# Two transfers per slot on a queue, one-hots of phase B on ScalarE, half a bias and a scaled table in a four-layer graph network

### What does this kernel compute?

```python
h = jnp.maximum(_layernorm(x, axis=-1), 0.0)
x = x + sage2(h)                    # twice: relu(h @ W_self + (segment_sum(h[src], dst) / max(deg, 1)) @ W_neigh + b)
h = jnp.maximum(_layernorm(x, axis=-1), 0.0)
x = x + segment_sum(h[dst], src)    # edges reversed
h = jnp.maximum(_layernorm(x, axis=-1), 0.0)
x = x + relu(sum_r segment_sum((h[src] @ W[r]) * (type == r), dst) + h @ W_loop.T)
h = jnp.maximum(_layernorm(x, axis=-1), 0.0)
x = x + segment_sum(h[src] * w[:, None], dst)
```

### What does the change do?

Six things are changed.

- `BY_ACT` gets B: there ScalarE makes `place`, and L861 leaves VectorE.
- The stores: `by_scalar` is true for A, B and C. There the first store stays on ScalarE. E's store goes to SyncE, two slots ahead, behind the fetch, and C's `store_normed` goes to SyncE behind the fetch of xb. SyncE then has two transfers per slot in B, C and E and one in A; D keeps three.
- `edge_scale` is divided: ScalarE writes max(row, 0) into `far`, right behind its Square and after waiting for it (semaphore `edge_clipped`), and VectorE multiplies the group's part of the table `hot`, 128 x 32, by the reciprocal. L901 leaves VectorE.
- In A the two pairs of product matmuls come first, and the bias matmul behind them covers only the half of the columns that isn't zero, 256 of 512.
- In D, turn and evacuate are seven slots ahead, not six.
- `land`, the waits for the last stores at a phase's end, follow the stores to their queues.

```diff
--- before.py
+++ after.py
@@ -24,7 +24,7 @@
 PC = 16
 NP = NB * BLK // (128 * PC)
 FREED = 1024
-BY_ACT = ("C", "E",)
+BY_ACT = ("B", "C", "E",)
 FAR = 1.0e6
 EPS = 1e-5
 ROUND = float(3 << 22)
@@ -554,8 +554,8 @@
         taken, primed = sem(q("slot_taken")), sem(q("primed"))
         gathered, landed = S("gathered"), sem(q("landed"))
         if edge_norm:
-            edge_total, edge_centred, edge_squared, edge_varied, edge_rooted, edge_inverse, edge_scaled = (
-                sem(q(n)) for n in ("edge_total", "edge_centred", "edge_squared", "edge_varied", "edge_rooted", "edge_inverse", "edge_scaled"))
+            edge_total, edge_centred, edge_squared, edge_clipped, edge_varied, edge_rooted, edge_inverse, edge_scaled = (
+                sem(q(n)) for n in ("edge_total", "edge_centred", "edge_squared", "edge_clipped", "edge_varied", "edge_rooted", "edge_inverse", "edge_scaled"))
         if degrees:
             clamped, inverse = S("clamped"), S("inverse")
         if relational:
@@ -564,6 +564,7 @@
         block = ctx.enter_context(nc.Block())
         lead = LEAD
         norm_lead = 2 if relational else 1
+        by_scalar = tag in ("A", "B", "C")
         n_out = 2 if bias else int(x_to is not None) + int(h_to is not None)
 
         def view(t):
@@ -657,9 +658,11 @@
             own_ahead, x_ahead = lead if relational else 5, 8 if chained else norm_lead + 3
             steps(sp, [*([(fetch_block(h_of, hb, own_in, turn_out if relational else whole, relational), own_ahead)] if own else []),
                        *([(fetch_block(x_of, xb, x_in, summed if chained else mixed, chained), x_ahead)] if x_of else []),
-                       *([(store(sp), 0)] if relational else [])])
-            if relational:
-                land(sp, stored, n_out, 0)
+                       *([(store(sp), 2 if chained else 0)] if not by_scalar else []), *([(store_normed(sp), 0)] if norm else [])])
+            if not by_scalar:
+                land(sp, stored, n_out, 2 if chained else 0)
+            if norm:
+                land(sp, h_stored, 1, 0)
             if own:
                 land(sp, own_in, 1, own_ahead)
             if x_of:
@@ -716,10 +719,11 @@
                 until(pe, turn_out[u], r + 1)
                 v, c = before(u, r, 2)
                 until(pe, mixed[v], c)
-                nc.tensor.matmul(ps_mix[u % 2][:, :], keepers["ones3"][:, :], keepers[bias][:, :], start=True, stop=False, skip_group_check=True)
                 for j in range(2):
-                    mm = nc.tensor.matmul(ps_mix[u % 2][:, j * 256:(j + 1) * 256], turned[:, u % 2, j, :],
-                                          keepers[weights][:, :, :, :].rearrange("p c s d -> p (c s d)"), start=False, stop=(j == 1), skip_group_check=True)
+                    nc.tensor.matmul(ps_mix[u % 2][:, j * 256:(j + 1) * 256], turned[:, u % 2, j, :],
+                                     keepers[weights][:, :, :, :].rearrange("p c s d -> p (c s d)"), start=(j == 0), stop=False, skip_group_check=True)
+                mm = nc.tensor.matmul(ps_mix[u % 2][:, :].rearrange("p (c s d) -> p c s d", s=2, d=D)[:, :, 1, :], keepers["ones3"][:, :],
+                                      keepers[bias][:, :].rearrange("p (c s d) -> p c s d", s=2, d=D)[:, :, 1, :], start=False, stop=True, skip_group_check=True)
                 mm.then_inc(product_made[u], 1)
 
 
@@ -743,7 +747,7 @@
                 mm.then_inc(messages, 1)
 
             if relational:
-                steps(pe, [(transpose, 13, "pair"), (front, 5), (multiply, 12, "pair"), (turn, 6)])
+                steps(pe, [(transpose, 13, "pair"), (front, 5), (multiply, 12, "pair"), (turn, 7)])
             elif bias:
                 steps(pe, [(product, 1), (turn, 2), (front, 5)])
             else:
@@ -790,7 +794,11 @@
                 until(act, edge_centred, g + 1)
                 act.sem_inc(taken, 1)
                 until(act, edge_varied, g)
-                nc.scalar.activation(edge_sq[:, :, :], far[:, bass.ds(g * G + 1, G), 0:D], ACT.Square).then_inc(edge_squared, 1)
+                rows = far[:, bass.ds(g * G + 1, G), 0:D]
+                nc.scalar.activation(edge_sq[:, :, :], rows, ACT.Square).then_inc(edge_squared, 1)
+                until(act, edge_squared, g + 1)
+                act.sem_inc(taken, 1)
+                nc.scalar.activation(rows, rows, ACT.Relu).then_inc(edge_clipped, 1)
 
             def edge_root(g):
                 until(act, edge_varied, g + 1)
@@ -812,21 +820,15 @@
 
             of_edges = [(edge_squares, 14, "group"), (edge_root, 11, "group")] if edge_norm else []
             if relational:
-                steps(act, [(kinds_evacuate, 13, "pair"), (evacuate, 6), (receive, 12, "pair"), *([(placing, 7)] if by_act else [])])
+                steps(act, [(kinds_evacuate, 13, "pair"), (evacuate, 7), (receive, 12, "pair"), *([(placing, 7)] if by_act else [])])
             elif norm:
-                steps(act, [(root, 1), (squares, 2), (placing, 7), *of_edges, (store(act), 2), (store_normed(act), 0)])
+                steps(act, [(root, 1), (squares, 2), (placing, 7), *of_edges, (store(act), 2)])
             elif bias:
                 steps(act, [(activate, 1), (evacuate, 2), *([(placing, 7)] if by_act else []), (store(act), 0)])
-            elif sage:
-                steps(act, [*([(placing, 7)] if by_act else []), (store(act), 0)])
             else:
-                steps(act, [(placing, 7), *of_edges, (store(act), 2)])
-            if chained:
-                land(act, stored, 1, 2)
-                if norm:
-                    land(act, h_stored, 1, 0)
-            elif not relational:
-                land(act, stored, n_out, 0)
+                steps(act, [*([(placing, 7)] if by_act else []), *of_edges, *([(store(act), 0)] if by_scalar else [])])
+            if by_scalar:
+                land(act, stored, n_out if not norm else 1, 2 if chained else 0)
 
         @block.vector
         def _(dve):
@@ -897,9 +899,10 @@
 
             def edge_scale(g):
                 until(dve, edge_inverse, g + 1)
-                rows = far[:, bass.ds(g * G + 1, G), 0:D]
-                v.scalar_tensor_tensor(out=rows, in0=rows, scalar=0.0, in1=edge_st[:, 0, 3, :].unsqueeze(2).to_broadcast([128, G, D]),
-                                       op0=ALU.max, op1=ALU.mult).then_inc(edge_scaled, 1)
+                dve.sem_inc(taken, 1)
+                until(dve, edge_clipped, g + 1)
+                picks = hot[:, bass.ds(g * G + 1, G), :]
+                v.tensor_tensor(picks, picks, edge_st[:, 0, 3, :].unsqueeze(2).to_broadcast([128, G, C]), ALU.mult).then_inc(edge_scaled, 1)
                 if isinstance(g, int) and g == NG - 1:
                     dve.wait_ge(edge_scaled, NG)
                     dve.sem_inc(edge_scaled, FREED)
```

### What did one profiled run look like?

One profiled execution on the slowest core, in us unless ns is written; L12 is line 12 of the kernel. 1 busy time (PEld: TensorE's weight loads), 2 busy tenths in 40 slices (PEclk: granted clock), 3 DMA queues, 4 the chain that ended last, 5 costly groups with the idle time before them and its releaser, 6 DMA issues. The chain is left out here.

```text
span 4762.2 us, 96046 instructions
## 1 busy us (share of the span) xinstructions
PE 3403.8 (71%) x16137; PEld 2469.3 (52%) x16137; DVE 3514.3 (74%) x9598; ACT 1459.8 (31%) x3623; POOL 3077.8 (65%) x2754
## 2 busy tenths in 40 slices
PE   4888888812999994555545656565899999657777
PEld 3444444411777773333334444443788888545556
DVE  6888888832999986877877888886677777556665
ACT  1222222200333220000005555554333333156666
POOL 2777777777777707888837777300888881077772
PEclk9777777755999997988888898988999999979999
DMA  1222222201555544555543444333344443334444
GB/s 41 90 94 85 91 93 85 85 11 44 159 159 159 160 136 116 147 142 143 145 122 105 125 126 124 111 103 100 99 126 124 126 125 109 101 92 123 121 121 116
DMA packets 536419, 533.48 MB, mean 112 GB/s; under 512 B 107794, under 2 KB 485906, under 8 KB 536340
## 3 DMA queue, kind: packets, MB, share of 16 engines
q1 hardware_dynamic: 255284, 252.16, 17.6%
q10 hardware_dynamic: 193248, 214.52, 12.8%
q0 software_dynamic: 87808, 66.01, 8.0%
HBM read 288.61 MB, written 243.70 MB: 112 GB/s over the span
## 5 line engine op out<-in xcount | busy, mean ns | idle before, releaser
L672 POOL DMA_INDIRECT far<-X,edges x784 | 836.2, 1067 | 509.2 <-POOLq L48 270.8
L672 POOL DMA_INDIRECT far<-Y,edges x784 | 919.5, 1173 | 357.3 <-issue 227.1
L672 POOL DMA_INDIRECT far<-H,edges x392 | 516.3, 1317 | 414.7 <-POOLq L48 295.4
L699 PE MATMUL B_ps_sum<-B_spread,B_place 128*128 128x256 f32 x1278 | 378.6, 440 | 312.2 <-issue 147.6
L152 POOL DMA_INDIRECT placed_dst<-load,row x392 | 401.7, 1025 | 189.6 <-issue 119.3
L699 PEld LDWEIGHTS B_ps_sum<-B_spread,B_place 128*128 128x128 f32 x1278 | 258.1, 216 | 432.6 <-issue 256.6
L152 POOL DMA_INDIRECT placed_src<-load,row x392 | 402.6, 1027 | 119.5 <-issue 119.5
L351 DVE SCALAR_TENSOR_TENSOR junk<-iota,blk,acc 128x208 f32<-128x208 f32 x784 | 333.5, 426 | 155.8 <-PE acc L213 133.7
L699 PE MATMUL A_ps_sum<-A_spread,A_place 128*128 128x260 f32 x1278 | 318.0, 385 | 155.3 <-DVE A_spread L870 154.2
L696 PE MATMUL C_ps_sum<-C_xb,ident 128*128 128x256 f32 x418 | 160.8, 470 | 356.2 <-DVE C_spread L870 229.7
L699 PE MATMUL C_ps_sum<-C_spread,C_place 128*128 128x256 f32 x1254 | 358.0, 429 | 0.0
(11 more groups left out here) (247 smaller groups left out, 7881.6 us busy)
## 6 DMA issues: line engine op xcount, KB each, us to landing
D_hb<-H SPq DMA_DIRECT2D x216, 128.0 KB
E_xb<-X SPq DMA_DIRECT2D x216, 128.0 KB
A_hb<-S SPq DMA_DIRECT2D x213, 128.0 KB
B_hb<-S SPq DMA_DIRECT2D x213, 128.0 KB
D_xb<-X SPq DMA_DIRECT2D x213, 128.0 KB
B_xb<-in_x SPq DMA_DIRECT2D x212, 128.0 KB
C_xb<-X SPq DMA_DIRECT2D x212, 128.0 KB
out_x<-E_agg ACTq DMA_DIRECT2D x210, 128.0 KB
```

What stands on the lines that cost most here:

```text
L672: nc.gpsimd.indirect_dma_start(out=far[:, c + 1, 0:D], out_offset=None, in_=io[rows_of][0:NB * BLK, :], in_offset=bass.IndirectOffsetOnAxi ...
L699: mm = nc.tensor.matmul(p[:, 0:sums], place[:, u, k, :], rows.rearrange("p c d -> p (c d)"), start=(k == 0 and not relational and not chai ...
```

### How long did it take before?

| | us |
|---|---|
| median of 3 runs | 4758.53 (4751.5 to 4762.98) |
| the profiled execution | 4764.02 |
| its span (first to last instruction) | 4762.2 |
| placing of edges, until A's first gather | 1141.8 |
| A, from its first gather to B's | 646.1 |
| B | 688.9 |
| C | 842.2 |
| D | 839.1 |
| E, to the end | 604.1 |

### What did the forecast say?

Bounds: A TensorE and VectorE alike, B GpSimd's gathers, C ScalarE and VectorE waiting on each other, D SyncE close to TensorE, E gathers, then ScalarE. 0 - 58 - 118 - 15 + 5 = -186 us gave 4572 us, range 4530 to 4655.

### Faster or slower?

New time over old: 0.9551, so faster.

| | before | after |
|---|---|---|
| median of 4 runs, us | 4757.1 | 4543.3 |
| lowest to highest, us | 4751.5 to 4763.0 | 4539.8 to 4547.8 |
| profiled execution (span), us | 4764.0 (4762.2) | 4539.8 (4538.0) |

The ratio is 0.9551, with a 95% interval of 0.9534 to 0.9567. The forecast was 4572 us with a range of 4530 to 4655.

What follows compares the result with a forecast made beforehand.

Steps and rivals of the forecast that it cites:

- VectorE's pitch is untouched, so A gets 0: Phase A: half bias frees TensorE at most 40 us, VectorE's pitch stays; 0 us, bounds -2 to +4.
- the waiting time L^2/2P: Phase B: average gather wait behind unbroken VectorE rows of length L in slots P; 0.14 us less per gather, -56 us.
- Rival 3: Phase B: gathers and two-input VectorE operations exclude each other wholly; -92 in place of -58 us, total 4538; chance 0.04.
- VectorE at 13.2 us per group: Phase C: VectorE becomes the bound at 13.2 us per group; -118 us together, bounds -60 to -135.
- Rival 1: Phase C gives half: ScalarE and VectorE hand-overs keep 1.1 us per group; total 4631 us; chance 0.14.
- from 3.75 to 3.67: Phase D: turning a slot earlier ends TensorE's copy wait, SyncE's three transfers then bound the slot; -15 us.
- +13: Phase E behind the last gather: SyncE's fetch and store take 2.5 us per slot, over 2.09 before; +13 us.
- -8: Phase E while gathers run: without L901's held time, 0.02 us less per gather; -8 us.

Runs made afterwards that it cites:

- e12: Changed kernel; A: full bias behind the product plus three idle bias matmuls; B: idle sum behind L962; D: store from ScalarE. A 654.7 us, median 4430.4 us.
- e2: Changed kernel; A: full bias behind the product; B: idle sum behind L962; C, E: edge work as before; D: store from ScalarE. 4473.3 us.
- e11: Changed kernel; A: full bias behind the product plus one idle bias matmul; B: idle sum behind L962; D: store from ScalarE. A 661.2 us, median 4430.6 us.
- e3: Changed kernel; A: window's subtraction moved ahead of the one-hots; D, E: store from ScalarE. A 704.4 us, median 4501.5 us.
- e4: Changed kernel; A: no VectorE register load; B: extra compare behind the spread; C: extra sum; D: store from ScalarE, turn six ahead. 4580.8 us.
- e5: Changed kernel; A: stores by SyncE; B: VectorE's steps of one slot in dependent order; D, E: store from ScalarE. 4460.3 us.
- e1: Changed kernel; A: old product; B: extra compare behind L962; C: H's stores on ScalarE; D: turn six ahead; E: store from ScalarE. 4786.7 us.
- e7: Changed kernel; A: idle ScalarE copy ahead of its stores; B: extra maximum with a constant behind L962; D, E: store from ScalarE. 4490.3 us.
- e10: Kernel before; B: idle sum between L959 and L861; A: ScalarE's stores ahead of its copy of the turned block. B 648.7 us, median 4901.9 us.

### Why was the prediction right and where it was wrong?

**A, missed: "VectorE's pitch is untouched, so A gets 0".** The half bias did free TensorE, 2.91 to 2.76 us by its start-to-start times, 0.04 us of it by the order alone (2.87 with the full bias behind). VectorE's operations kept their lengths, too, but not its pitch. What the step overlooked is that two engines within 2 ns of each other don't only share a bound: TensorE also held VectorE in step. VectorE's loads by when they start behind the first of ScalarE's two stores of a slot (1200 to 1660 us; number of loads, mean ns; the last two columns are the mean of all loads in ns and the slot in us):

| | paced by | 0 to 0.5 us | 0.5 to 0.6 | 0.6 to 0.9 | 0.9 to 1.2 | 1.2 to 1.6 | from 1.6 on | load | slot |
|---|---|---|---|---|---|---|---|---|---|
| before | TensorE | 49: 303 | | | | | 109: 307 | 306 | 2.914 |
| e12 | TensorE | | | | | | 156: 305 | 306 | 2.951 |
| after | VectorE | | | 29: 535 | 53: 336 | 71: 476 | | 440 | 3.001 |
| e2 | VectorE | 10: 310 | 20: 309 | 64: 490 | 33: 329 | 27: 417 | 1: 394 | 408 | 2.978 |
| e11 | VectorE | 31: 307 | 12: 305 | 65: 490 | 12: 330 | 28: 476 | 7: 307 | 416 | 2.983 |

A load is long on average when it starts 0.6 to 0.9 or 1.2 to 1.6 us behind that issue. In e3 it is long from 1.1 us on (0.67 to 0.80 us at 1.1 to 1.2), where the changed kernel's loads at 1.1 to 1.2 took 0.31, so the distance from the issue isn't the whole rule. The stretches lie ahead of and around the beginnings of the two stores' packets, at 0.8 and some 0.4 us later; from 1.8 us on, while packets still flow, a load is short. SyncE's loads show the same two stretches. Where TensorE paces, it starts the matmuls of a sum 1.7 us behind the start of the spread on average (2.1 in e12), the stores come late, and no load meets their beginning; where VectorE paces, they start 0.8 us behind the spread (0.9 in e2, 1.0 in e11), and the stores' beginning falls on the loads of most slots, in the changed kernel of every slot. Shown are the load's part (e4: left out, 2.80 us), the store's part in the load's length (e5: stores elsewhere, loads 0.311 us; its slot doesn't tell, since hb held it) and the pace's part (e11 against e12, one execution each). What in the chip makes the load wait stays open.

**B, right in kind, too small by 36 us: the waiting time L^2/2P.** The measured excess per gather fell from 0.356 us to 0.11, where the step had scaled it to 0.22. The traces allow a closer look than that formula. Take from the end of each gather that lasted over 0.965 us the 0.817 us that it needs once it is let in: in all phases looked at, A to E of several kernels, that moment lies at the end of one of VectorE's operations, half of them within 1 to 2 ns and 95% within 5. Most are let in at the end of the very operation in which they asked (some 0.12 us behind their start), even where the next one follows without a gap. Some are passed over there and wait for the end of the next or of the one after it. Of 352 gathers in B:

| | delayed by one end only | mean us | passed over | mean us | B, us |
|---|---|---|---|---|---|
| before | 128 | 0.19 | **98** | **1.01** | 688.9 |
| e1, compare put back | 104 | 0.21 | **95** | 0.99 | 677.7 |
| e4, compare behind the spread | 156 | 0.18 | 40 | 1.13 | 634.4 |
| e7, maximum with a constant | 142 | 0.18 | 44 | 0.93 | 627.4 |
| e10, before with idle sum | 350 | 0.22 | 0 | | 648.7 |
| after | 181 | 0.19 | 4 | 0.76 | 595.0 |
| e5, dependent order | 157 | 0.14 | 0 | | 584.2 |
| e2, after with idle sum | 127 | 0.14 | 0 | | 577.4 |

So 98 x 1.01 of some 124 us of waiting in the kernel before were from gathers passed over, 90 of which had asked in L959, with L861 right behind it, and the change took just these away. The step's picture was a row that holds for its whole length against requests spread evenly. Of 131 gathers that asked in L959, 57 were let in at the row's end, with L870, as the picture has it, 33 at L861's end and 41 at L959's own. The row of the changed kernel (L973, L954, L962, L872, no gap between their starts either) passes hardly any request over, and requests aren't spread evenly but fall into step with VectorE's round. In e10 every gather but two asks in L963 or L874, 175 in each. What decides that one operation passes a request over and another doesn't stays open.

TensorE's granted clock also differs between these kernels in B: 0.87 on average before, 0.91 after, 1.00 in e2 and e10. It is not what sets the gathers. In the changed kernel they last 1.05 us both in the stretches at 1.2 GHz and in those at 2.4 GHz, against 1.00 in e2. In the kernel before they are even shorter at the lower level, 1.02 us against 1.42, and 97 of the 98 passed over fall at the higher one. The lower level is granted around and behind the pauses in which VectorE waits for a group to land, and gathers run undisturbed there: it was granted from 2102.3 to 2109.1 us, for example, where VectorE had stood from 2100.2 to 2104.1 us and four gathers in a row took 0.94 us.

Rival 3, the full lock, gave B 92 us, within 2 us of the measured 94, and it is wrong all the same. By it VectorE and GpSimd would need 3.96 us per slot before and 3.49 after; while gathers ran they took 3.20 and 2.70 (344 gathers in 550 us, 333 in 450, two per slot). It also could not have more work on VectorE shorten B, as in e2 and e10. A right difference from two wrong absolutes is worth nothing. What the forecast had right is the place: e1 and e10 show that the compare right behind L959 is what held the gathers, by putting it back and by parting the two.

**C, right: VectorE at 13.2 us per group.** It is 13.0 us, steady through the phase (15.46 before), and VectorE's waits for ScalarE are gone; -133 lies inside the bounds. The term was 15 us too small: per group VectorE's idle time fell by 1.7 us as counted, but the rest of its round by 0.75 where 0.5 was counted. Rival 1 (half) needed the two engines to keep holding each other up. e1 shows what the step treated as two separate savings: the edges' Relu on ScalarE **without** moving H's stores costs 40 us, the move alone gives 104, both give 133.

**D, right in kind, half in size: the slot "from 3.75 to 3.67".** SyncE is the bound, as said, and once it is relieved (e2, e3) D falls by another 80 us, to TensorE's 3.45 us per slot. e4 and e1 separate the two locks: turning a slot earlier gives 7 us under SyncE's limit and 69 us without it. The step's "before" was the slot of one place. The mean was 3.71 us, since the last tenth runs at 3.4 in that code (also in e1 and e10), and there the changed kernel, at 3.75, is slower. It gains in the first two tenths (3.43 and 3.60, against 3.78 and 3.75); its mean is 3.68.

**E: +13 right, -8 too small and for the most part from another cause.** The stretch behind the start of the last gather went from 77.4 to 90.6 us, 13 us as worked out. The part with gathers gave 17 us, not 8, and most of it came with the store's move, not with L901: in e2, with the old scaling back and the store on SyncE, this part takes 514.1 us, for 526.7 before and 509.6 after; in the seven kernels without the old scaling and with the store on ScalarE it takes 515 to 524. That ScalarE's store would win the 13 us back, as e1 and e3 expected, is refuted: the stretch behind the last gather returned to 78 to 81 us, but the gathers went from about 1.00 us on average (0.991 to 1.002) to 1.03 (1.012 to 1.035), and E's length is 600 us either way (mean of four kernels with SyncE's store 598.9, of seven with ScalarE's 599.8). Why the gathers lengthen wasn't tried.

### What carries over to other kernels?

Where two engines have nearly the same round, ask not only which one is the next bound but what the first was keeping in step: relieving it can move transfers onto a register load that no view counts. What VectorE's work costs GpSimd's gathers hangs on which operation follows which, so look at the longest gathers one by one and at what ran at their start and at their end; parting two operations, by order or by an idle sum, can be worth as much as removing one. And a store on a queue that already has two transfers per slot is best found by counting issues per slot against the longest engine's round, as in D, where moving one store was worth more than anything else that was left.
